# Two changes at once in a fused graph network and expert layer: half-block TensorE rounds in layer 0, a front end spread over more than a round in layer 1

## Chip, cores and metric

The kernel runs on one core of one Trainium2 chip. The metric is the device time of one launch in microseconds (us), lower is better. The engines are TensorE (PE; its weight loads are listed as PEld), VectorE (DVE), ScalarE (ACT), GpSimd (POOL) and SyncE (SP).

## The reference, cut to what matters

There are 6250 nodes with 256 features, 206,250 edges of 8 types sorted by target, and 5 node types. `_rgcn_conv` is a graph convolution: a mean per target and edge type over the sources' rows, weights per type from 4 bases, a root weight and a bias. Two of them follow each other, then a linear map chosen by the node's type, and a mixture of 8 experts of which two count.

```python
def _rgcn_conv(x, edge_index, edge_type, basis, comp, root, bias):
    W = jnp.einsum('rb,bde->rde', comp, basis)
    h = jnp.einsum('nd,rde->nre', x, W)
    msg = h[src, edge_type]
    seg = dst * R + edge_type
    sums = jax.ops.segment_sum(msg, seg, num_segments=n * R)
    cnt = jax.ops.segment_sum(jnp.ones((msg.shape[0],)), seg, num_segments=n * R)
    mean = sums / jnp.maximum(cnt, 1.0)[:, None]
    return mean.reshape(n, R, -1).sum(axis=1) + x @ root + bias
...
x = x + gnn(layernorm(x))            # conv, relu, conv, relu, linear by node type
xn = layernorm(x) * gamma + beta     # experts
w = softmax of the two largest of xn @ Wr + br, spread over 8 experts
y = sum over e of w[e] * (gelu(xn @ W1[e] + b1[e]) @ W2[e] + b2[e])
return x + y
```

## The kernel before

The nodes form 98 blocks of 64, two to a pair (49 pairs). A block has 64 nodes x 8 types = 512 sums, one PSUM bank wide, for each half of the 256 features (`S[0]`, `S[1]`) and for the counts (`C`). Its edges form 18 tiles of 128 edges; the last is gathered by POOL only where a block needs it, and PE always runs all 18. A tile touches 64 neighbouring sums, `COLS`, at a column that is only known at run time.

POOL's `gathers` fetches a tile with one indirect DMA (L556) into `slot[:, k]`, 18 slots, one for each tile of a block. It waits at each third tile (`RUN`) until PE has used the three slots of the block before (`used`). So POOL can be up to a block ahead.

PE's `Block.tile` makes one-hot products. In layer 0 one matmul adds the counts (L1224) and six add the three bf16 parts of two feature halves (L1228); in layer 1 only the six. Columns are packed four to a word of 6-bit fields; PE's sequencer loads a word into a register for each four tiles (`off`, four words per block) and shifts and masks it. Tile 0 and tile 17 have fixed columns. A value load gives the count that the 18th tile's gather has to reach (`last_count`). The first matmul of a block on a bank starts it, the last stops it.

In layer 0 PE's loop runs over the 98 blocks (L1395). After a block DVE's `scale` takes the counts (L927), inverts them (L928) and multiplies both banks (two products, L934); the next block waits for that (`sc_ready`), since there is one set of banks. DVE then mixes the types by the 4 bases (L902, 32 operations per pair). After an even block PE transforms the pair before (L1256, L1260, 40 matmuls), after an odd one it turns it and makes layer 1's root term (L1269, L1274, 10 matmuls).

In layer 1 PE's loop runs over pairs p = 2 to 48, 47 rounds (L1416). A round of `dense` runs three pairs at a time: the 8 experts of pair r = p-2 (`ups` L1311, GELU on ACT L689, `downs` L1324, `expert` on DVE L1011), the front end of q = p-1 (`transform`, `typed` L1288 to L1291 with DVE L977, layer norm, `turn_normed` L1297, `logits`) and the tiles of both blocks of p, woven in one by one. The front end begins after downs(4) and ends with the round; the router's top two (`margin`, `route`) follow at the head of the next. ACT's order per round is tanh, gelu 0 to 3, the copy of `wfT`, gelu 4 and 5, relu, gelu 6, the first deviation of the layer norm, gelu 7, the second, `xnT`; it has five table loads of some 1.28 us.

The order on every engine is written out by hand; between engines only semaphores count.

Of the kernel before, what the change touches and what calls it, by code (L numbers as in the profile page):

```python
# [11 lines left out]
I32 = mybir.dt.int32  # L12
# [38 lines left out]
WORDS = (TILES - 2) // FIELDS  # L51
# [17 lines left out]
def build(nc, x, src, dst, etype, ntype, basis0, comp0, root0, bias0, basis1, comp1, root1, bias1,  # L69
          lin_w, lin_b, gamma, beta, Wr, br, W1, b1, W2, b2, out):  # L70
    with ExitStack() as ctx:
# [66 lines left out]
        xnT = sb("xnT", [P, HALVES, P], F32)  # L138
        lg = sb("lg", [P, EXPERTS], F32)
# [4 lines left out]
        wfull = sb("wfull", [P, 2, EXPERTS], F32)  # L144
# [66 lines left out]
        last_count = sb("last_count", [1, 2, BLOCKS], I32)  # L211
# [52 lines left out]
        used = {k: sem(f"used{k}") for k in range(RUN - 1, TILES, RUN)}  # L264
        hot_ready = sem("hot_ready")
# [20 lines left out]
        xnT_done = sem("xnT_done")  # L286
        lg_done = sem("lg_done")
# [30 lines left out]
        def summed(eng, G, h, back=0):  # L318

            eng.wait_ge(used[TILES - 1], G * 2 + (START + h + 1 - back))  # L320
# [15 lines left out]
        def _(sp):  # L336
# [3 lines left out]
            for q in (sc_ready, relu_done, rest_done, b2_added, mid_done, lo_done, znT_done, lin_acc, feat_saved, *used.values()):  # L340
                sp.sem_inc(q, START)
            for i, a in enumerate((dst, etype, src)):
                sp.dma_start(raw[:, i, :], a.rearrange("(p c) -> p c", p=EROWS)).then_inc(raw_in[i], 16)
# [73 lines left out]
            def load_edges(h, G, p):  # L417
                summed(sp, G, h, back=2)
# [39 lines left out]
            for h in range(2):  # L458
                load_edges(h, 0, 0)
# [14 lines left out]
            def first_layer(p):  # L474
                for h in range(2):
                    load_edges(h, p, p)
                store_inv(p - 1)
# [29 lines left out]
            for h in range(2):  # L507
                load_edges(h, PAIRS, 0)
                load_inv(h, PAIRS, 0)
            with sp.Fori(1, PAIRS) as p:  # L510
                for h in range(2):
                    load_edges(h, p + PAIRS, p)
                    load_inv(h, p + PAIRS, p)
# [6 lines left out]
        def _(gp):  # L520
# [7 lines left out]
            gp.memset(ones_b[:, :], 1.0)  # L528
            gp.memset(eps_col[:, :], EPS)
# [25 lines left out]
            def gather(layer, h, k):  # L555
                gp.indirect_dma_start(out=slot[:, k, :], out_offset=None, in_=table[layer],  # L556
                                      in_offset=bass.IndirectOffsetOnAxis(ap=idx[:, h, k:k + 1], axis=0)).then_inc(gathered[k], 16)

            def gathers(layer, G):
                blocks = [gp.snap(G * 2 + (START + h)) for h in range(2)]  # L560
                for h in range(2):
                    n = blocks[h]
                    gp.wait_ge(idx_in[h], G * 48 + 48)
                    for k in range(TILES):
                        if k % RUN == 0:

                            gp.wait_ge(used[k + RUN - 1], n)
                            plain()
                        if k < TILES - 1:
                            gather(layer, h, k)  # L570

                    with gp.If(gp.value_load(last_tile[0:1, bass.ds((G - layer * PAIRS) * 2 + h, 1)], min_val=0,
                                             max_val=1)):
                        gather(layer, h, TILES - 1)
# [33 lines left out]
            with gp.Else():  # L608
                with gp.Fori(0, PAIRS) as p:
# [7 lines left out]
        def _(act_):  # L617
# [79 lines left out]
            def dense(q=None, r=None, n=P):  # L697
                if r is not None:
                    act_.wait_ge(margin_done, r + 1)
                    sc.activation(soft[:, 1:2], soft[:, 0:1], ACT.Tanh, scale=0.5).then_inc(tanh_done, 1)  # L700
                    for e in range(4):
                        gelu(r, e)
                    act_.wait_ge(wfT_ps, r + 1)
                    sc.activation(wfT[:, :], T2[0:EXPERTS, 256:256 + P], ACT.Copy).then_inc(wfT_done, 1)
                    for e in range(4, 6):
                        gelu(r, e)
                if q is not None:
                    relu(1, q + PAIRS, q)
                if r is not None:
                    gelu(r, 6)  # L710
                if q is not None:
                    deviation(q, 0)
                if r is not None:
                    gelu(r, 7)
                if q is not None:
                    deviation(q, 1)
                    act_.wait_ge(znT_done, START + q + 1)
                    for k in range(HALVES):
                        last = sc.activation(xnT[:, k, :], T2[:, k * P:(k + 1) * P], ACT.Identity,
                                             bias=beta_sb[:, k:k + 1], scale=gamma_sb[:, k:k + 1])  # L720
                    last.then_inc(xnT_done, 1)
# [4 lines left out]
            dense(q=0)  # L726
            with act_.Fori(2, PAIRS) as p:
                dense(q=p - 1, r=p - 2)
            dense(q=PAIRS - 1, r=PAIRS - 2)
# [5 lines left out]
        def _(dve):  # L735
# [75 lines left out]
            field = base[:, 1:TILES - 1].rearrange("p (w j) -> p w j", j=FIELDS)  # L811
            ch.link(v.tensor_copy(word, field[:, :, FIELDS - 1]))
            for j in range(FIELDS - 2, -1, -1):
                ch.link(v.scalar_tensor_tensor(out=word, in0=word, scalar=float(1 << FIELD), in1=field[:, :, j],
                                               op0=ALU.mult, op1=ALU.add))
# [30 lines left out]
            ch.link(v.tensor_scalar(last_count[:, 0, :], C[0:1, 2 * P:2 * P + BLOCKS], 16.0, None, ALU.mult))  # L846

            v.tensor_scalar(last_count[:, 1, :], C[0:1, 2 * P:2 * P + BLOCKS],
# [602 lines left out]
```

## Time and profile before

| | |
|---|---|
| median of 3 runs | 5975.96 us (5974.23 to 5999.19) |
| profiled execution | 5968.31 us |
| its span, first to last instruction | 5966.5 us |
| mean granted clock of TensorE | 0.771 |
| layer 0, blocks | from 179 to some 2810 us |
| layer 1, loop of 47 rounds | from some 3018 to 5903 us |
| busy over the span | PE 70%, DVE 50%, POOL 55%, ACT 17% |

Busy shares over the whole span are a mean of two stages that have different limits, so the stages are read one by one. Times of matmuls are modelled, and register, branch and semaphore instructions are not counted as busy. "<-issue" behind an idle time means that the engine waited for nothing that the profile shows.

### The profile page before, as it was taken

The page shows a single profiled execution, that of the slowest core. Times are in us where ns is not written, and L with a number is a line of the kernel's source. Part 1 is how long each engine was busy: PE and PEld are TensorE (multiplying, and loading weights), DVE is VectorE, ACT ScalarE, POOL GpSimd, SP SyncE. Part 2 cuts the span into 40 slices and gives each one's busy share as a digit, 9 for nine tenths or more (in the row PEclk, how much of TensorE's full clock was granted, in tenths as well). Part 3 has the DMA queues.
Part 4 walks back from the last instruction along what each step waited for, and adds up shares of the span by engine and source line. Part 5 has one row for each costly group of instructions (what it writes and reads, how often), then busy time and mean ns, then how long its engine had stood idle before and what let it go on. Part 6 is the DMA issues. An engine that isn't in the chain of part 4 may idle for free.

```text
span 5966.5 us, 119596 instructions
## 1 busy us (share of the span) xinstructions
PE 4193.9 (70%) x38119; PEld 3490.1 (58%) x38120; DVE 2996.3 (50%) x6579; ACT 996.3 (17%) x2518; POOL 3286.9 (55%) x3374
## 2 busy tenths in 40 slices
PE   1355555655565555655488888888888888888888
PEld 1244444444444444444377777777777777777777
DVE  5355455555555555555345445455454554544544
ACT  3000000000000000000023223232222322322223
POOL 0566666666666666664655555555555555555551
PEclk9955555555555555555699999999999999999999
DMA  4455444444444444443544444444444444444441
GB/s 147 148 152 152 139 130 132 126 133 129 131 131 130 127 131 131 130 132 101 141 122 120 122 121 123 121 119 122 124 118 122 120 122 122 123 121 121 114 125 43
DMA packets 344658, 749.04 MB, mean 126 GB/s; under 512 B 128323, under 2 KB 167806, under 8 KB 344430
## 3 DMA queue, kind: packets, MB, share of 16 engines
q0 software_dynamic: 215040, 662.09, 39.6%
q1 hardware_dynamic: 115510, 70.49, 4.4%
q10 hardware_dynamic: 14076, 16.04, 0.7%
q8 instruction: 19, 0.31, 0.0%
q14 instruction: 13, 0.11, 0.0%
HBM read 719.00 MB, written 29.35 MB: 125 GB/s over the span
## 4 chain that ended last, share of the span: by engine, by line
PE 46%; issue 26%; another core or an unknown queue 10%; DVE 10%; ACT 5%; DMA 1%; POOL 1%; DVEq 0%; SPq 0%; ACTq 0%; POOLq 0%
PE bank L1228 13%; PE bank L1324 10%; PE bank L1311 9%; PE bank L1260 5%; PE bank L1224 5%; DVE scaled L934 2%; DVE mixed L902 2%; ACT act L689 2%; ACT L689 2%; ACT L695 1%; PE bank L1288 1%; PE bank L1289 1%; DVE inv L928 1%; PE bank L1256 1%
## 5 line engine op out<-in xcount | busy, mean ns | idle before, releaser
L556 POOL DMA_INDIRECT slot<-table,idx x3354 | 3281.2, 978 | 2527.0 <-issue 1037.2
L1228 PE MATMUL bank<-hot,slot 128*128 (+1 forms) x21168 | 1525.0, 215 | 581.6 <-issue 551.7
L1228 PEld LDWEIGHTS bank<-hot,slot 128*128 128x128 bf16 x21168 | 1184.2, 110 | 846.5 <-issue 718.7
L1311 PE MATMUL bank<-xnT,ffn_w 128*128 128x128 f32 x6272 | 904.4, 289 | 61.1 <-issue 33.0
L1324 PE MATMUL bank<-ffn_w,act 128*128 128x256 f32 x3136 | 897.8, 417 | 47.5 <-ACT act L689 44.0
L1224 PE MATMUL bank<-hot,ones_b 128*128 x1764 | 401.9, 228 | 626.0 <-issue 427.6
L1311 PEld LDWEIGHTS bank<-xnT,ffn_w 128*128 128x128 f32 x6272 | 782.6, 196 | 88.3 <-issue 80.5
L1224 PEld LDWEIGHTS bank<-hot,ones_b 128*128 128x128 bf16 x1764 | 183.0, 104 | 871.5 <-issue 798.5
L1324 PEld LDWEIGHTS bank<-ffn_w,act 128*128 128x128 f32 x3136 | 576.8, 202 | 131.4 <-ACT act L689 49.2
L927 DVE TENSOR_SCALAR inv<-bank 128x512 f32<-128x512 f32 x98 | 67.8, 691 | 1137.8 <-PE bank L1228 626.8
L902 DVE SCALAR_TENSOR_TENSOR mixed<-scaled,comp_sb,mixed 128x256 f32<-128x256 f32 x1372 | 574.1, 481 | 12.2
L902 DVE SCALAR_TENSOR_TENSOR mixed<-scaled,small,mixed 128x256 f32<-128x256 f32 x1372 | 573.9, 481 | 12.2
L689 ACT ACTIVATE act<-bank,small 128x128 f32<-128x128 f32 x1568 | 440.7, 369 | 827.9 <-PE bank L1311 422.4
L934 DVE TENSOR_TENSOR scaled<-bank,inv 128x512 f32<-128x512 f32 x392 | 377.0, 1038 | 334.5 <-remote 265.2
L1260 PE MATMUL bank<-mixed,basis_sb 128*128 128x128 f32 x3136 | 483.0, 309 | 24.9 <-issue 22.9
L1260 PEld LDWEIGHTS bank<-mixed,basis_sb 128*128 128x128 f32 x3136 | 459.1, 225 | 35.3 <-issue 32.3
L1011 DVE SCALAR_TENSOR_TENSOR o<-bank,wfull,o 128x256 f32<-128x256 f32 x343 | 163.8, 477 | 483.1 <-PE bank L1324 254.2
L1288 PE MATMUL bank<-linw_sb,hcur 128*128 128x256 f32 x490 | 213.3, 525 | 174.0 <-DVE x L977 148.9
L928 DVE RECIPROCAL inv<-inv 128x512 f32<-128x512 f32 x98 | 328.6, 3353 | 3.3
L918 DVE TENSOR_TENSOR hot<-iota_b,rel 128x1152 bf16<-128x1152 bf16 x196 | 264.5, 1351 | 28.6 <-issue 18.0
L663 ACT ACTIVATE hcur<-bank,small 128x128 f32<-128x128 f32 x98 | 30.6, 363 | 1464.2 <-remote 1238.3
L1288 PEld LDWEIGHTS bank<-linw_sb,hcur 128*128 128x128 f32 x490 | 94.2, 240 | 183.3 <-DVE x L977 157.2
(147 smaller groups left out, 2318.2 us busy)
## 6 DMA issues: line engine op xcount, KB each, us to landing
slot<-table,idx POOLq DMA_INDIRECT x3354
inv<-inv_d SPq DMA_DIRECT2D x98, 256.0 KB
table<-ffn_w SPq DMA_DIRECT2D x7, 1344.0 KB, 6.0
table<-parts ACTq DMA_DIRECT2D x49, 192.0 KB
ffn_w<-in_L_ffn_W_dram SPq DMA_DIRECT2D x16, 512.0 KB
xcur<-in_x_dram SPq DMA_DIRECT2D x48, 128.0 KB
out_dram<-o ACTq DMA_DIRECT2D x48, 128.0 KB
ffn_w<-in_x_dram SPq DMA_DIRECT2D x6, 896.0 KB, 9.2
```

The lines of the kernel that those rows point to most:

```text
L556: gp.indirect_dma_start(out=slot[:, k, :], out_offset=None, in_=table[layer], in_offset=bass.IndirectOffsetOnAxis(ap=idx[:, h, k:k + 1], a ...
L689: last = sc.activation(act[:, e % 2, c, :], HP[e % 2][:, c * P:(c + 1) * P], ACT.Gelu, bias=b1_sb[:, e * HCH + c:e * HCH + c + 1])
L902: ins = v.scalar_tensor_tensor(out=mixed[:, b, :, :], in0=scaled[:, :, r, :], scalar=s, in1=mixed[:, b, :, :], op0=ALU.mult, op1=ALU.add)
L918: v.tensor_tensor(hot[:, h, :, :], iota_b[:, :].unsqueeze(1).broadcast_to([P, TILES, COLS]), rel[:, h, :].unsqueeze(2).broadcast_to([P, TI ...
L928: ch.link(v.reciprocal(iv, iv))
L934: last = v.tensor_tensor(scaled[:, k, :, h * BD:(h + 1) * BD].rearrange("p r n -> p n r"), S[k][:, :].rearrange("p (n r) -> p n r", r=R), ...
L1224: t.matmul(C[:, at], ones_b[:, :], oh, start=(k == 0), stop=(k == TILES - 1), skip_group_check=True)
L1228: last = t.matmul(S[f][:, at], slot[:, k, q * D + f * P:q * D + (f + 1) * P], oh, start=(k == 0 and q == 0), stop=(k == TILES - 1 and q == ...
L1260: last = t.matmul(T[:, o_ * P:(o_ + 1) * P], basis_sb[:, b, k, o_ * P:(o_ + 1) * P], mixed[:, b, k, :], start=(layer == 1 and n == 1), sto ...
L1288: t.matmul(Y, hcur[:, 0, :], linw_sb[:, j, 0, :], start=True, stop=False)
L1311: last = t.matmul(HP[e % 2][:, c * P:(c + 1) * P], w1_sb[:, e, k, c * P:(c + 1) * P], xnT[:, k, :], start=(k == 0), stop=(k == HALVES - 1))
L1324: last = t.matmul(YP[e % 2][:, 0:D], act[:, e % 2, c, :], w2_sb[:, e, c, :], start=(c == 0), stop=(c == HCH - 1))
```

## The change

In layer 0 PE's loop has 196 iterations, one for each half block of 9 tiles. The 9 tiles use fixed slots (`slot[:, 0:9]`), with semaphores of their own (`landed`, `landed_last`, `freed`), so POOL can be 9 tiles ahead. The column words are packed by half: three words for each half block, with all columns dynamic. At a block's first half three matmuls of one zero column start the three banks, and all others add to them. Each half loads the count that `landed_last` has to reach; one gather into slot 9, made once, lifts that count above zero. The transform follows after the second half of an even block and the turn after that of an odd one. POOL waits for all slots ahead of layer 1, which keeps 18 slots.

In layer 1 a round works on four pairs: experts of r = p-2, front end of a = p-1, the second block of y = p, the first block of x = p+1. The front end comes early: transform after ups(1), typed after downs(1), `turn_normed` after ups(4), logits after downs(3). The normed rows go to a new buffer `xnext`, which ACT copies to `xnT` at the end of the round; the router's result waits in `wfull[:, 2]` and is taken at the end (`take_weights`). The loop has 46 rounds, with one more round ahead of it.

```diff
 # POOL
+                            if layer == 0:
+                                gp.wait_ge(freed[j + RUN - 1], p * 4 + (START + 2 * h + half))
...
+                                gather(0, h, k, j, landed[j])
...
+                gather(0, 0, 0, HALF, landed_last)
                 with gp.Fori(0, PAIRS) as p:
                     gathers(0, p)
                 gp.wait_ge(parts_out, 16 * PAIRS)
-                with gp.Fori(PAIRS, 2 * PAIRS) as p:
+                for q in freed.values():
+                    gp.wait_ge(q, START + 2 * BLOCKS)
+                with gp.Fori(0, PAIRS) as p:
                     gathers(1, p)
 # PE, layer 0
+            def half_block(m):
+                n = m >> 1
+                pe.wait_ge(sc_ready, n + START)
+                pe.wait_ge(hot_ready, n + 1)
+                with pe.If((m & 1) == 0):
+                    for z in (C, *S):
+                        t.matmul(z[:, 0:1], ones_b[:, :], zero_b[:, :], start=True, stop=False, skip_group_check=True)
+                part = bass.ds(m & 3, 1)
+                full = pe.snap(m * 16 + 16, min_val=16)
+                for j in range(HALF):
+                    if j % FIELDS == 0:
+                        word = word_register(part, j // FIELDS)
+                    at = columns(word, j % FIELDS)
+                    oh = hot_halves[:, part, j, :]
+                    pe.wait_ge(landed[j], full if j < HALF - 1 else n * 16 + 16)
+                    if j == HALF - 1:
+                        pe.wait_ge(landed_last, pe.value_load(last_half[:, :, :].rearrange("a n f -> a (n f)")[
+                            0:1, bass.ds(m, 1)], min_val=16, max_val=32 * BLOCKS))
+                    t.matmul(C[:, at], ones_b[:, :], oh, start=False, stop=(j == HALF - 1), skip_group_check=True)
...
+                    if j % RUN == RUN - 1:
+                        last.then_inc(freed[j], 1)
...
-                with pe.Fori(0, BLOCKS) as n:
-                    Block(0, n).more(TILES)
-                    with pe.If(n > 1):
-                        p = ((n >> 1) - 1).with_bounds(min_val=0, max_val=PAIRS - 2)
-                        with pe.If((n & 1) == 0):
+                with pe.Fori(0, 2 * BLOCKS) as m:
+                    half_block(m)
+                    with pe.If(m > 3):
+                        p = ((m >> 2) - 1).with_bounds(min_val=0, max_val=PAIRS - 2)
+                        with pe.If((m & 3) == 1):
                             transform(0, p, p)
-                        with pe.Else():
+                        with pe.If((m & 3) == 3):
                             turn(p)
 # PE, layer 1: the new order of a round
                 ups(0)
+                more = open_block(y, 1)
+                ups(1, (1, 2))
+                if a is not None:
+                    transform(1, a + PAIRS, a)
+                downs(0, (1, 1))
+                ups(2, (1, 1))
+                downs(1, (1, 1))
                 for j in range(TYPES + 1):
+                    if a is not None:
+                        typed(a, j, r)
                     if j < TYPES:
                         more(1)
+                ups(3, (1, 1))
+                downs(2, (1, 1))
+                ups(4)
...
+                    turn_normed(a)
+                downs(3)
...
+                    logits(a)
+                more = open_block(x, 0)
+                ups(5, (1, 2))
+                downs(4, (1, 2))
+                ups(6, (1, 2))
...
+                downs(5, (1, 2))
                 ups(7, (1, 1))
...
+                downs(6, (1, 1))
+                downs(7, (1, 1))
 # ACT: new order gelu 0, gelu 1, relu, gelu 2, both deviations, gelu 3, xnext, gelu 4, tanh, gelu 5, gelu 6, wfT, gelu 7
+                    act_.wait_ge(xnext_done, a + 1)
+                    sc.activation(xnT[:, :, :], xnext[:, :, :], ACT.Copy).then_inc(xnT_done, 1)
 # PE
             def up(r, e, half):
+                if half == 0 and e == 0:
+                    pe.wait_ge(xnT_done, r + 1)
 # DVE: new order one-hots of x, root and masks, expert 0, 1, typed, expert 2, scale of y, mixes 0 to 3, margin,
 # mixes 4 to 7, expert 3, route, then
+                    for e, (first, last_) in ((4, (8, 16)), (5, (16, 24)), (6, (24, MIXES))):
...
+                    if x is not None:
+                        plain(3)
+                        one_hots(1, 1, x + PAIRS)
+                        scale(1, 0, x + PAIRS, x)
                     if r is not None:
                         expert(r, 7)
+                    if a is not None:
+                        take_weights(a)
```

## Rows read from the trace of the kernel before

**Rows 1.** Windows: start:end, length, each engine's busy us (instructions), PEclk, DMA share, GB/s.

```profile
300.00:2640.00 2340.00, 1383.22 (x13245) 1073.51 (x13246) 1242.00 (x1979) 62.26 (x175) 1487.65 (x1499) 0.56 0.47 134
3018.00:5903.00 2885.00, 2461.14 (x21875) 2133.99 (x21873) 1435.45 (x3912) 831.67 (x2093) 1505.40 (x1562) 0.93 0.43 120
1024.40:1031.00 6.60, 5.46 (x63) 3.95 (x63) 0.00 (x0) 0.21 (x1) 4.72 (x5) 0.50 0.41 113
1031.00:1038.00 7.00, 2.49 (x21) 1.63 (x21) 0.00 (x0) 0.00 (x0) 3.78 (x4) 0.50 0.47 132
2843.00:2857.00 14.00, 5.61 (x67) 3.88 (x68) 0.00 (x0) 0.00 (x0) 10.64 (x12) 0.50 0.58 158
2857.00:2873.00 16.00, 1.96 (x10) 0.93 (x10) 0.00 (x0) 0.00 (x0) 9.48 (x11) 0.50 0.50 142
```

**Rows 2.** Groups by line, 1000 to 2400 us, layer 0: count, busy, mean; idle before, releasers.

```profile
L556 POOL DMA_INDIRECT slot<-table,idx x896 | 887.2, 990 | 516.2 <-issue 244.8 <-remote 192.0 <-PE bank L1228 79.4
...
L1228 PE MATMUL bank<-hot,slot 128*128 x5667 | 488.0, 232 | 228.6 <-issue 227.9
...
L1224 PE MATMUL bank<-hot,ones_b 128*128 x944 | 215.2, 228 | 321.0 <-issue 238.1 <-DVE scaled L934 74.6
```

**Rows 3.** Timeline around one block of layer 0: start, length, instruction, idle before it.

```profile
1012.42 0.69 DVE L927 TENSOR_SCALAR inv<-bank 128x512 f32<-128x512 f32 x1 [2.50 <-PE bank L1228]
...
1016.53 1.94 DVE L934 TENSOR_TENSOR scaled<-bank,inv 128x512 f32<-128x512 f32 x2
...
1018.86 0.20 PE L1224 MATMUL bank<-hot,ones_b 128*128 x1 [0.28 <-issue]
...
1024.98 0.94 POOL L556 DMA_INDIRECT slot<-table,idx  x1 [2.01 <-PE bank L1228]
...
1026.59 0.23 PE L1224 MATMUL bank<-hot,ones_b 128*128 x1
...
1027.21 0.23 PE L1224 MATMUL bank<-hot,ones_b 128*128 x1
...
1028.23 0.23 PE L1224 MATMUL bank<-hot,ones_b 128*128 x1 [0.42 <-issue]
```

**Rows 4.** Timeline at the end of a run of gathers, straight code of layer 1.

```profile
2868.59 0.95 POOL L556 DMA_INDIRECT slot<-table,idx  x1 [0.30 <-issue]
...
2871.14 0.21 PE L1228 MATMUL bank<-hot,slot 128*128 128x64 bf16 x1 [2.58 <-issue]
...
2873.26 0.93 PE L1228 MATMUL bank<-hot,slot 128*128 128x64 bf16 x14 [0.50 <-issue]
```

**Rows 5.** Groups by line, 3000 to 5800 us, layer 1's loop.

```profile
L556 POOL DMA_INDIRECT slot<-table,idx x1536 | 1480.6, 964 | 1319.4 <-PE bank L1228 541.8 <-remote 402.5 <-issue 374.3
...
L1311 PE MATMUL bank<-xnT,ffn_w 128*128 128x128 f32 x5744 | 831.4, 289 | 57.3 <-issue 31.5 <-DVE hot L918 23.5 <-DVE scaled L934 0.2
...
L1324 PE MATMUL bank<-ffn_w,act 128*128 128x256 f32 x2874 | 829.7, 419 | 44.5 <-ACT act L689 41.0 <-issue 3.3
...
L1228 PE MATMUL bank<-hot,slot 128*128 128x64 bf16 x9684 | 550.1, 197 | 53.6 <-issue 50.7 <-DVE o L1011 1.1
...
L1288 PE MATMUL bank<-linw_sb,hcur 128*128 128x256 f32 x450 | 198.7, 531 | 169.2 <-DVE x L977 147.2 <-issue 21.4
...
L1297 PE MATMUL bank<-ident,zn 128*128 128x128 f32 x90 | 21.0, 317 | 75.9 <-DVE zn L958 63.8 <-issue 12.1
```

**Rows 6.** Timeline of PE in one round of layer 1: four downs, twice.

```profile
4012.25 1.11 PE L1324 MATMUL bank<-ffn_w,act 128*128 128x256 f32 x4
...
4039.80 1.72 PE L1324 MATMUL bank<-ffn_w,act 128*128 128x256 f32 x4
```

**Rows 7.** DMA queues, 300 to 2640 us: packets, MB, share of 16 engines.

```profile
q0 software_dynamic: 95943, 294.84, 44.7%
q1 hardware_dynamic: 31064, 9.15, 1.8%
q10 hardware_dynamic: 6336, 8.65, 1.0%
```

More of the change, by code:

```diff
@@ L50 @@
 FIELDS, FIELD = 4, 6
-WORDS = (TILES - 2) // FIELDS
+HALF = TILES // 2
+HWORDS = -(-HALF // FIELDS)
+WORDS = 2 * HWORDS
 class Chain:
@@ L316, in build, with summed @@
         sums_in = [sem(f"sums_in{i}") for i in range(2)]
-        def summed(eng, G, h, back=0):
-            eng.wait_ge(used[TILES - 1], G * 2 + (START + h + 1 - back))
+        def summed(eng, layer, G, h, back=0):
+            if layer == 1:
+                eng.wait_ge(used[TILES - 1], (G - PAIRS) * 2 + (2 * START + h + 1 - back))
+            elif not isinstance(G, int) or G > 0 or h >= back:
+                eng.wait_ge(freed[HALF - 1], G * 4 + (START + 2 * (h + 1 - back)))
         def is_general(eng):
@@ L415, in plain, with load_edges @@
                 sp.sem_inc(sp_waited, 1)
-            def load_edges(h, G, p):
-                summed(sp, G, h, back=2)
+            def load_edges(layer, h, G, p):
+                summed(sp, layer, G, h, back=2)
                 plain()
@@ L707, in dense @@
[L707 to L713, printed above, removed]
-                    gelu(r, 7)
[L715 to L721, printed above, removed]
+                    gelu(r, 7)
@@ L922, in scale @@
             def scale(layer, h, G, p):
-                summed(dve, G, h)
+                summed(dve, layer, G, h)
                 iv = inv[:, h, :]
@@ L1061, in body @@
                     if r is not None:
-                        route(r)
-                    for e, (first, last_) in enumerate(((0, 12), (12, 20), (20, 28), (28, MIXES))):
-                        if q is not None:
-                            mix_bases(1, q + PAIRS, first, last_)
+                        expert(r, 2)
+                    if y is not None:
+                        scale(1, 1, y + PAIRS, y)
+                        mix_bases(1, y + PAIRS, 0, 4)
+                    if a is not None:
+                        margin(a)
@@ new lines, in columns @@
+            def columns(word, field):
+                col = bass.RuntimeValue.of_register_unchecked(word, min_val=0, max_val=1 << 27)
+                col = (col >> (FIELD * field)) & (SLOTS - R)
+                return bass.ds(col.with_bounds(min_val=0, max_val=TOP), COLS)
+            off_words = off[:, :, :].rearrange("a h (f w) -> a (h f) w", f=2)
+            hot_halves = hot[:, :, :, :].rearrange("p h (f j) c -> p (h f) j c", f=2)
+            def half_block(m):
[17 more added lines that the diff above has]
+                    t.matmul(C[:, at], ones_b[:, :], oh, start=False, stop=(j == HALF - 1), skip_group_check=True)
+                    for f in range(HALVES):
+                        for q in range(PARTS):
+                            last = t.matmul(S[f][:, at], slot[:, j, q * D + f * P:q * D + (f + 1) * P], oh,
+                                            start=False, stop=(j == HALF - 1 and q == PARTS - 1),
+                                            skip_group_check=True)
+                    if j % RUN == RUN - 1:
+                        last.then_inc(freed[j], 1)
```

313 lines of the change are left out of this document (172 added, 141 removed).

## The prediction

> **What bounds the kernel now.** I read the table of windows first, because the kernel has two stages with different limits. Between 300 and 2640 us (layer 0) PE is busy 1383 of 2340 us and POOL 1488; between 3018 and 5903 us, which the 47 rounds of layer 1's loop fill, PE is busy 2461 of 2885 us and POOL 1505 [rows 1]. So neither engine is full in layer 0, and in layer 1 PE is near its end but 424 us short, 9 us of each 61.4 us round.
>
> Next the size of a block. Layer 0 issues 18 x 7 matmuls per block, and 40 (transform) and 10 (turn) per pair: 151 per block. 13,245 matmuls in 2340 us make 87.7 blocks of 26.7 us, with 1499 / 87.7 = 17.1 gathers each [rows 1]. The groups by line give a gather 0.990 us [rows 2], and the timeline 0.30 us ahead of the next [rows 4], so POOL needs 17.1 x 1.29 = 22.0 us of a block; the other 4.7 us it stands still.
>
> Why does PE not run faster while POOL still has tiles ahead of it? The timeline of a block shows two known terms: counts complete at 1012.42, reciprocal, two products, first matmul of the next block at 1018.86, 6.4 us in which the sums can't be added to (one set of banks); and tiles at 0.62 us each (1026.59, 1027.21), or 1.02 us where a column word is loaded (1027.21 to 1028.23), so a load costs 0.40 [rows 3]. Seventeen intervals at 0.62 and five loads would be 12.5 us, with the tail 19 us. The other 7 are "issue" time: 228 us ahead of 5667 sums, and 238 ahead of the counts [rows 2].
>
> That "issue" time has a pattern, seen best in code without a loop. Back-to-back gathers run from before 2843 to 2869.5 us. PE executes 67 matmuls and 68 weight loads in the first 14 us, then only 10 and 10 in the next 16 [rows 1]; single matmuls stand 0.7 to 2.6 us apart, until 2873.26, after the gathers had paused, when 14 follow at once [rows 4]. In layer 0 a run of gathers begins at 1024.98: 63 matmuls and 63 loads pass in 6.6 us, then 21 in 7 us [rows 1, 3]. So PE gets some 126 to 135 instructions per uninterrupted run of gathers, and is then starved until POOL pauses, for 2.01 us ahead of the run at 1024.98 [rows 3]. This gives a rule of thumb: period = POOL's own time + (PE's instructions / 130) x 2 us. Layer 0: 22.0 + 302 / 130 x 2 = 26.7, as observed. Layer 1: 1536 gathers in 2800 us are 33.7 per round, at 0.964 + 0.30 us 42.6 us [rows 5]; 2 x 21,875 / 47 = 931 instructions add 14.3: 56.9, below the 61.4 observed, so there other waits still count. The rule is a fit; why gathers starve PE, no row tells.
>
> In layer 1 PE's named waits in 2800 us (45.6 rounds) are: typed matmuls on DVE 147.2, the normed transpose on DVE 63.8, downs on GELU 41.0 [rows 5]: 252 us, 5.5 per round. "Issue" ahead of the sums and the ups is 50.7 + 31.5, 1.8 per round [rows 5]. After such gaps the clock is lower: four downs take 1.11 us in one place and 1.72 in another shortly after a gap [rows 6]. A mean granted clock of 0.93 over the loop [rows 1], made of the levels 0.5 and 1.0 (1.2 and 2.4 GHz), means 14% of the time at the lower, 8.6 us of a round, of which half, 4.3 us, would be extra if all of it were work; I take 3, since part of it is gap.
>
> **Part one: layer 0 in half blocks.** Removed: nothing that computes. The 18 tiles, their 126 matmuls, the scale and the transform remain, and the single set of banks keeps the 6.4 us. Added per block: two more word loads (six instead of four) and one more value load, 3 x 0.40 = 1.2 us [rows 3]; three one-column matmuls that clear the flags, at most the 0.22 us of one matmul each [rows 2], 0.6 us; a second loop head and branch, now in the middle of the block and not under DVE's scale. No row shows a branch alone; from the end of the scale (1016.53 + 1.94) to the next block's first matmul is 0.39 us with its wait [rows 3], so I take 0.4 for the second head, with 1.3 (three such) as the upper end for its four tests. Sum: 2.2 us, at most 3.1. Moved: POOL waits on nine slots, not 18, so it can be 9 tiles ahead: 9 x 1.29 = 11.6 us, more than the 6.4 us in which PE frees nothing. Depth alone should cost nothing; if that cover were gone, a late tile would cost PE one gather, 1.3 us. One priming gather (1.3 us) and POOL's wait at the change of layer until all tiles are summed (three gathers late, 3.9 us) are 5 us once.
>
> How much of the 2.2 us shows? PE's starved time ends when POOL pauses, and POOL's pauses are its slack: PE that takes longer per tile lets POOL catch up and pause sooner. By the rule of thumb only the instructions count: three matmuls with their loads, 308 for 302, +0.1 us; if the sequencer's own instructions count too (some 60 more on some 390 per block, counted in the code), 15% of 4.7, +0.7. Below: if shorter runs feed PE without starving, 4.7 goes and 2.1 comes, -2.6. Above: nothing is hidden, +3.1. I take +0.3, near the rule that fits the rows: +30 us over 98 blocks, with -255 and +300 as ends.
>
> **Part two: layer 1's front end spread.** The tiles per round, experts and typed matmuls stay. For PE, typed follows downs(1), and DVE reaches it right after expert 1, no longer behind eight mixes, scale and expert 5; the normed transpose has ups(3), downs(2) and ups(4) between it and typed; the first downs wait behind ups(1), three tiles and the transform. So the three named waits lose their causes: -5.5. The half-clock time that follows them may go too: -3. Added: one copy 128x256 on ACT per round against one table load less, both off PE's path as ACT is busy 832 of 2885 us [rows 1]; a wait of the first up on this copy, queued behind it all ups, but the copy follows GELU 7, which the last downs need anyway. What is late next: DVE's tail (mixes 8 to 32, experts 4 to 7, one-hot, scale) ahead of the next round's front end; DVE is busy 1435 / 47 = 30.5 us of a round [rows 1], so it has room, but its order is fixed: if the front end comes to stand behind that tail, a scale of 1.94 us [rows 3] shows on PE.
>
> Against this, POOL. With PE faster, POOL's pauses shrink, and by the rule of thumb a round can't be under about 57. I take -5.5 plus 2.0 of new starvation (one more pause), -3.5 per round: -165 us over 47. Ends: -8.5 (waits and half clock gone, no new starvation), -400; and +1 (what PE wins is starved away, and the first up meets the copy), +47.
>
> **Sum.** 5968.3 (profiled; span 5966.5) + 30 - 165 + 5 = 5838, say 5840. The median of the runs, 5976, is 8 us (0.13%) above the profiled one, so the forecast stands for either. 0.5%, 30 us, is about what a measurement of this kernel can tell from no change.
>
> **The rivals.**
> - Both parts pay: starvation doesn't grow and the clock comes back in layer 1 (-400), layer 0 at +30: 5600. For: PE's ideal work there is 2461 / 47 = 52.4 us [rows 1]. Against: starvation was there wherever gathers ran long. Chance 0.17.
> - Other side: layer 0's added sequencer work is fully exposed, +3.1 x 98 = +300, layer 1 -165: 6105. Place: the second loop head and the loads in mid-block. It decides from +1.7 us per block (165 / 98). For: a tile's 7 matmuls at the pace of the 14 that passed in 0.93 us would need 0.47 [rows 4], and take 0.62 [rows 3], so the sequencer, not the array, sets the pace. Against: 4.7 us of slack. Chance 0.22, of which 0.05 for a jump back that itself costs more than the 0.39 us above, by the 1.7 that decides. The Trainium skill ("Runtime: NRT & Kernel Launch", Instruction fetch mechanics) has a rule of that kind: a taken branch to a target outside the current two-page window must first fetch the page, which speaks against jumping back twice as often. The queues in 300 to 2640 us, with 88 jumps back, show software and hardware DMA and no instruction packet [rows 7], so this trace doesn't bear the rule out.
> - The change does not do what it says: layer 1's waits go, and starvation or the late DVE takes their place, 0 to +1 per round: 5968 + 30 + 5 = 6005, up to 6050. For: POOL's need plus pauses, 56.9, is only 4.5 us below the round. Against: the waits that go are on DVE and ACT, not on POOL. Chance 0.12.
> - The forecast, 5700 to 5950 by itself: 0.49.
>
> **How the numbers follow.** Faster: 0.17 plus most of 0.49: 0.64. Slower: 0.22 and a part of the third: 0.25. Same 0.11. The range from 5600 to 6100 leaves out the far ends of the first two rivals.
>
> **What would show it.** Layer 0 block period near 27.0 us with 0.40 us gaps at six word loads; POOL's "PE" idle larger than now. Layer 1 round near 58 us; typed and transpose waits under 1 us per round; "issue" ahead of sums and ups up from 1.8 to some 4 us. The prediction is wrong if the block period moves by over 1.7 us either way, or if a new named wait of over 3 us per round stands in layer 1: the first up on the copy, or the transform on the mixes.

## The result and the profile after

The changed kernel takes 6327.59 us (median of 10 runs, 6308.20 to 6337.45) against 5976.37 for the kernel before beside it: 1.0571 times as long, 95% interval 1.0550 to 1.0592. The forecast was 5840, range 5600 to 6100. The profiled execution has a span of 6308.1 us, granted clock 0.746.

Both parts lost. The last reciprocal of layer 0 starts at 3089.6 us, before at 2802.7: 287 us later. From there to PE's last matmul it is 3213.5 us for 3158.5: 55 more. Per block and per round, measured in the traces as the mean distance of two reciprocals, and of two executions of the router's index search:

```
                     block of layer 0   round of layer 1
before                    26.63               62.4
after                     29.75               63.5
```

A block costs 3.12 us more, so 97 distances of blocks come to some 303 us. Layer 0 ends only 287 us later, since its first reciprocal comes 18 us earlier (205.1 us for 223.1). With 18 free slots the kernel before starts with 21 gathers in a row, and PE makes nine matmuls in the 16.6 us up to 204.4; with nine slots POOL pauses after 13 gathers.

The windows of the changed kernel, with the columns of [rows 1]: layer 0, then layer 1's loop. PE's busy time per block is that of before (15.5 us for 15.7); the time over which it is stretched is longer.

```profile
300.00:2900.00 2600.00, 1356.17 (x13500) 1078.58 (x13500) 1233.76 (x1977) 62.29 (x175) 1467.12 (x1493) 0.56 0.43 120
3300.00:6190.00 2890.00, 2465.05 (x21529) 2117.84 (x21530) 1426.52 (x3848) 707.01 (x2008) 1547.80 (x1559) 0.93 0.42 119
```

The groups by line of layer 0, 1000 to 2400 us. Ahead of the sums (L1281) "issue" is 11.6 us where it was 227.9 [rows 2]: the starved trickle inside a tile is gone. Ahead of a tile's first matmul (L1278) it has grown from 238.1 to 330.8, and 88.5 us of waits for gathers have come. The wait for the scale, now ahead of the clearing matmuls (L1266), is 174.3 us where it was 74.6. The window holds 52.6 blocks before and 47.1 now.

```profile
L571 POOL DMA_INDIRECT slot<-table,idx x802 | 784.5, 978 | 616.9 <-PE bank L1281 253.0 <-issue 211.7 <-remote 152.2
...
L1281 PE MATMUL bank<-hot,slot 128*128 x5076 | 402.2, 233 | 12.4 <-issue 11.6
...
L1278 PE MATMUL bank<-hot,ones_b 128*128 x846 | 194.3, 230 | 429.6 <-issue 330.8 <-DMA slot<-table,idx 88.5
...
L1266 PE MATMUL bank<-zero_b,ones_b 128*128 128x1 bf16 x141 | 10.9, 168 | 184.7 <-DVE scaled L976 174.3 <-issue 10.3
```

The timeline of one block shows where. The first half runs from 1009.69; its ninth tile comes 1.93 us after the eighth (1014.31 to 1016.24), the tenth 2.87 us after that, at 1019.11; the medians over 80 blocks are 1.92 and 2.88. That is the sequencer: a word and a value load, then the loop's head. POOL stood still for 5.70 us until 1012.31, with all nine slots full, and so the last tiles wait for gathers (1025.14, 1027.38).

```profile
1008.66 0.23 PE L1266 MATMUL bank<-zero_b,ones_b 128*128 128x1 bf16 x3 [7.70 <-DVE scaled L976]
...
1009.69 0.23 PE L1278 MATMUL bank<-hot,ones_b 128*128 x1 [0.79 <-issue]
...
1012.31 1.15 POOL L571 DMA_INDIRECT slot<-table,idx  x1 [5.70 <-PE bank L1281]
...
1014.31 0.23 PE L1278 MATMUL bank<-hot,ones_b 128*128 x1
...
1016.24 0.23 PE L1278 MATMUL bank<-hot,ones_b 128*128 x1 [1.33 <-issue]
...
1019.11 0.23 PE L1278 MATMUL bank<-hot,ones_b 128*128 x1 [2.28 <-issue]
...
1025.14 0.23 PE L1278 MATMUL bank<-hot,ones_b 128*128 x1 [1.94 <-DMA slot<-table,idx]
...
1027.38 0.23 PE L1278 MATMUL bank<-hot,ones_b 128*128 x1 [1.64 <-DMA slot<-table,idx]
```

A second thing stands in the same trace. The last sums of an odd block end at 1058.1; DVE, idle for 25 us, and SP, which wait for the semaphore that these matmuls raise, both start only at 1062.4 and 1062.8, 1.7 us and more after POOL's run of eight gathers ended at 1060.6. It is no single case. From a block's last sum to DVE's start, with DVE free, it takes 3.7 us on average for odd blocks and 0.7 for even ones; in the kernel before it took 1.1 and 0.8.

```profile
1057.63 0.48 PE L1281 MATMUL bank<-hot,slot 128*128 x6
...
1059.69 0.95 POOL L571 DMA_INDIRECT slot<-table,idx  x1 [0.30 <-issue]
...
1062.36 0.69 DVE L969 TENSOR_SCALAR inv<-bank 128x512 f32<-128x512 f32 x1 [25.07 <-remote]
...
1062.76 0.34 SPq L459 DMA_DIRECT2D idx<-idx_d  x1
```

Layer 1's loop by line, 3300 to 6100 us. The waits named in the forecast have shrunk or gone (in brackets what they were in [rows 5]): typed on DVE 11.4 us (147.2), the transpose 1.2 in all (75.9), downs on GELU 25.3 (41.0). In their place stand "issue" ahead of ups, downs and sums, 23.3 + 93.1 + 105.8 us in 2800 us, 5.0 per round where it was 1.9, and two new waits, logits on `xnext` 81.3 and ups on the scale 53.4, 3.1 per round.

```profile
L1404 PE MATMUL bank<-xnT,ffn_w 128*128 128x128 f32 x5649 | 889.7, 308 | 77.2 <-DVE scaled L976 53.4 <-issue 23.3
...
L1417 PE MATMUL bank<-ffn_w,act 128*128 128x256 f32 x2832 | 830.7, 415 | 120.2 <-issue 93.1 <-ACT act L715 25.3
...
L1317 PE MATMUL bank<-hot,slot 128*128 128x64 bf16 x9522 | 563.4, 198 | 107.4 <-issue 105.8
...
L1377 PE MATMUL bank<-linw_sb,hcur 128*128 128x256 f32 x440 | 150.4, 423 | 16.8 <-DVE x L1019 11.4 <-issue 4.8
...
L1386 PE MATMUL bank<-ident,zn 128*128 128x128 f32 x90 | 18.6, 289 | 1.2 <-issue 0.8
...
L1394 PE MATMUL bank<-wr_sb,xnext 128*128 128x8 f32 x176 | 29.5, 276 | 81.3 <-ACT xnext L741 81.3
```

### The profile page after: what moved, and what is told of

It is laid out like the page before. It is cut to its first block, busy times and chain, and to the rows that moved or that the text cites. A ratio compares the mean times of both kernels' runs of the same rounds, so it can differ in the third digit from the quotient of the medians.

```text
span 6308.1 us, 123617 instructions
## 1 busy us (share of the span) xinstructions
PE 4213.0 (67%) x38413; PEld 3518.4 (56%) x38414; DVE 3005.2 (48%) x6582; ACT 882.3 (14%) x2470; POOL 3319.5 (53%) x3376
## 4 chain that ended last, share of the span: by engine, by line
PE 36%; another core or an unknown queue 24%; DVE 17%; issue 17%; ACT 2%; DMA 2%; POOL 1%; DVEq 0%; SPq 0%; POOLq 0%; ACTq 0%
PE bank L1417 10%; PE bank L1404 10%; DVE mixed L944 6%; PE bank L1317 5%; DVE inv L970 4%; PE bank L1349 3%; DVE scaled L976 2%; PE bank L1377 2%; PE bank L1378 2%; DVE hot L960 1%; POOL slot L571 1%; PE bank L1281 1%; DVE inv L969 1%; PE bank L1278 1%
## 5 line engine op out<-in xcount | busy, mean ns | idle before, releaser
L1404 PE MATMUL bank<-xnT,ffn_w 128*128 128x128 f32 x6272 | 975.3, 306 | 82.9 <-DVE scaled L976 56.6
L1278 PE MATMUL bank<-hot,ones_b 128*128 x1764 | 404.3, 229 | 922.4 <-issue 671.7
L1417 PE MATMUL bank<-ffn_w,act 128*128 128x256 f32 x3136 | 911.7, 414 | 124.9 <-issue 95.7
L1404 PEld LDWEIGHTS bank<-xnT,ffn_w 128*128 128x128 f32 x6272 | 851.5, 212 | 118.1 <-DVE scaled L976 63.2
L1281 PE MATMUL bank<-hot,slot 128*128 x10584 | 834.0, 232 | 21.9 <-issue 20.8
L1278 PEld LDWEIGHTS bank<-hot,ones_b 128*128 128x128 bf16 x1764 | 182.2, 103 | 1179.8 <-issue 1121.7
L1317 PEld LDWEIGHTS bank<-hot,slot 128*128 128x128 bf16 x10584 | 566.9, 103 | 389.5 <-issue 252.2
L1317 PE MATMUL bank<-hot,slot 128*128 128x64 bf16 x10584 | 641.0, 200 | 196.7 <-issue 174.3
L1281 PEld LDWEIGHTS bank<-hot,slot 128*128 128x128 bf16 x10584 | 603.7, 118 | 33.4 <-issue 28.9
L944 DVE SCALAR_TENSOR_TENSOR mixed<-scaled,small,mixed 128x256 f32<-128x256 f32 x1372 | 573.9, 481 | 12.2
L1349 PE MATMUL bank<-mixed,basis_sb 128*128 128x128 f32 x3136 | 483.7, 310 | 56.7 <-issue 52.6
L1266 PE MATMUL bank<-zero_b,ones_b 128*128 128x1 bf16 x294 | 23.2, 168 | 393.0 <-DVE scaled L976 350.1
```

Source lines behind the costliest of these rows:

```text
L944: ins = v.scalar_tensor_tensor(out=mixed[:, b, :, :], in0=scaled[:, :, r, :], scalar=s, in1=mixed[:, b, :, :], op0=ALU.mult, op1=ALU.add)
L1278: t.matmul(C[:, at], ones_b[:, :], oh, start=False, stop=(j == HALF - 1), skip_group_check=True)
L1281: last = t.matmul(S[f][:, at], slot[:, j, q * D + f * P:q * D + (f + 1) * P], oh, start=False, stop=(j == HALF - 1 and q == PARTS - 1), sk ...
L1317: last = t.matmul(S[f][:, at], slot[:, k, q * D + f * P:q * D + (f + 1) * P], hot[:, self.h, k, :], start=(k == 0 and q == 0), stop=(k == ...
L1349: last = t.matmul(T[:, o_ * P:(o_ + 1) * P], basis_sb[:, b, k, o_ * P:(o_ + 1) * P], mixed[:, b, k, :], start=(layer == 1 and n == 1), sto ...
L1404: last = t.matmul(HP[e % 2][:, c * P:(c + 1) * P], w1_sb[:, e, k, c * P:(c + 1) * P], xnT[:, k, :], start=(k == 0), stop=(k == HALVES - 1))
```

## The experiments

Times are medians; the ratio is to the kernel before on the same chip. Blocks and rounds are measured as above.

```
run                  us      ratio [95%]             block   round
l0_alone           6277.91  1.0497 [1.0461, 1.0534]  29.70   62.8
l1_alone           6030.98  1.0072 [1.0042, 1.0101]  26.61   63.9
nine_slots         6057.10  1.0132 [1.0095, 1.0168]  27.70   62.2
free_each          6133.27  1.0253 [1.0218, 1.0288]  27.78   63.5
no_value_load      6236.08  1.0446 [1.0417, 1.0476]  29.05   63.1
narrow_gather      5966.13  0.9992 [0.9977, 1.0007]  26.65   62.1
pause_both         7283.85  1.2202 [1.2172, 1.2231]  35.06   72.2
pause_l1           6453.90  1.0814 [1.0783, 1.0845]  26.63   71.6
one_by_one_before  6098.66  1.0194 [1.0155, 1.0233]  27.56   63.2
one_by_one_l1      6042.62  1.0100 [1.0069, 1.0131]  27.47   61.6
one_by_one_after   6036.14  1.0099 [1.0067, 1.0131]  27.88   61.2
third_before       4691.80  0.7854 [0.7830, 0.7879]  20.48   49.6
third_after        4959.89  0.8303 [0.8277, 0.8329]  23.83   48.1
hybrid             5953.30  0.9969 [0.9953, 0.9985]  26.59   61.8
```

**Which part.** `l0_alone` is the changed kernel with layer 1's edits undone, `l1_alone` the kernel before with these edits alone; the diff above is cut between them.

> Only the half-block round of layer 0, layer 1 as before. The trace of the changed kernel gives layer 0 some 280 us more (block 29.7 for 26.8 us) and layer 1 some 70 more. If the two parts don't touch each other, this run takes some 6255 us (+280). Rival: layer 0's loss comes only with the other part (shared buffers, order of the code): near 5970.

> Only layer 1's front end spread over more than a round, layer 0 as before. If the parts are independent: some 6040 us (+70), round 63.4 for 61.9 us. Rival, my forecast for this part: 5805 (-165). Second rival: the 9-slot layer is what costs layer 1 its time too (a worse start), then no difference, 5970.

+297 and +50 us, together 348 of the 351 of both: the parts hardly touch each other.

**Depth.** `nine_slots` keeps layer 0's loop over whole blocks (simplified; PE reads the same slots, and POOL waits for the last block ahead of layer 1):

```diff
-                gp.indirect_dma_start(out=slot[:, k, :], ...
+                gp.indirect_dma_start(out=slot[:, k % 9 if layer == 0 else k, :], ...
...
-                            gp.wait_ge(used[k + RUN - 1], n)
+                            if layer == 1: gp.wait_ge(used[k + RUN - 1], n)
+                            elif k >= 9: gp.wait_ge(used[k - 9 + RUN - 1], gp.snap(n + 1))
+                            else: gp.wait_ge(used[k + 9 + RUN - 1], n)
...
```

> The kernel before with nine slots in layer 0: its own loop over whole blocks, tile k in slot k mod 9, the second nine gathers wait for the first nine tiles of the same block. Theory depth: POOL fills nine slots during the scale, stands still, and PE then waits for gathers that come too late; most of the 280 us come with this alone, 6150 to 6260. Rival, the forecast's own step (depth costs nothing, the sequencer's added work costs): 5970. In between: the shares of the two.

+1.07 us per block, a third of the loss. Depth costs, but less than expected. In its trace, 1000 to 2400 us, PE waits 263.9 us for gathers, 5.2 per block, and 155.6 for the scale, 3.1 per block where it was 1.4; "issue" ahead of sums and counts falls from 8.9 to 3.9 us per block.

`free_each` is the changed kernel with `freed` raised after each tile:

```diff
-                        if k % RUN == 0:
-                            if layer == 0:
-                                gp.wait_ge(freed[j + RUN - 1], ...)
+                        if layer == 0:
+                            gp.wait_ge(freed[j], ...)
...
-                    if j % RUN == RUN - 1:
-                        last.then_inc(freed[j], 1)
+                    last.then_inc(freed[j], 1)
```

> The changed kernel with each of layer 0's nine slots freed by itself after its tile, not three at a time. Theory depth: POOL may start two tiles (1.2 us) earlier after a scale, twice per pair, so some 0.6 to 1.2 us per block less, 60 to 120 us less than the changed kernel's 6328. Rival (sequencer work): no change, or slower by the added waits on POOL.

1.97 us per block less, more than depth alone had cost: with nine slots it matters when a slot is freed.

**The sequencer.** `no_value_load` gathers layer 0's 18th tile always (POOL's test for it goes too):

```diff
-                    pe.wait_ge(landed[j], full if j < HALF - 1 else n * 16 + 16)
-                    if j == HALF - 1:
-                        pe.wait_ge(landed_last, pe.value_load(last_half[...]))
+                    pe.wait_ge(landed[j], full)
...
```

> The changed kernel without the value load in each half block: POOL gathers the 18th tile of layer 0 always, so the ninth wait of a half is like the other eight. Theory: the load costs PE's sequencer 0.9 us twice per block, fully exposed; POOL pays 0.9 gathers more (1.2 us), of which its pauses hide a part: 50 to 150 us less than the changed kernel's 6328. Rival (POOL's depth is all that counts): 1.2 us more per block, 6440.

The eighth to ninth tile falls from 1.92 to 1.07 us, so a value load is 0.85, and the block by 0.70 although POOL gathers more. The step into the second half stays 2.88.

**What holds PE up.** `narrow_gather` reads a third of the bytes, and PE multiplies the same part three times:

```diff
-                ...out=slot[:, k, :], out_offset=None, in_=table[layer],
+                ...out=slot[:, k, 0:D], out_offset=None, in_=table[layer].rearrange("n (q d) -> (n q) d", q=PARTS),
...
-                                            slot[:, k, q * D + f * P:q * D + (f + 1) * P], oh,
+                                            slot[:, k, f * P:(f + 1) * P], oh,
```

> The kernel before with gathers of a third of the bytes (256 of 768 columns per row, and not the right ones; PE multiplies the same part three times), the same number of gathers and descriptors. If the bytes moved hold PE up, 'issue' and the late signals go, and the block falls towards 22 to 24 us: 5600 to 5700. If it is the issuing of gathers, nothing changes but the gathers' own time: 5900 to 5970.

No change clear of noise. The gathers' queue moves a third of the bytes in half as many packets (columns and window of [rows 7], where it had 95943 and 294.84 MB), and "issue" ahead of sums and counts is 429.7 us in 1000 to 2400 us where it was 466.0. So it is neither the bytes nor the packets.

```profile
q0 software_dynamic: 47917, 98.26, 14.7%
```

`pause_both` and `pause_l1` make POOL wait for its own gather after each third:

```diff
+                        if layer in LAYERS and k % 3 == 2 and k < TILES - 1:
+                            gp.wait_ge(gathered[k], gp.snap(n * 16, min_val=16))
```

> The kernel before; after each third gather POOL waits until that gather has landed (some 1.2 us), in both layers, so no run of gathers is longer than three. Theory: PE's signals (increments of semaphores) and then PE itself are held up while gathers run back to back for over some 3 us. Then PE's 'issue' time in layer 0 (some 6 us per block) nearly goes, and a signal arrives at once; the block itself becomes POOL's, 22.0 + 5.7 x 1.2 = 28.8 for 26.6 us, and layer 1's round 44 + 11.7 x 1.2 = 58 or less than the 62.4 of now: 5970 + 215 - 200 = some 5985. Rival: the hold-ups have nothing to do with the runs of gathers: 'issue' stays and the pauses come on top, 6300 or more.

> Layer 1's front end spread, layer 0 as before, and POOL's pause after each third gather in layer 1 alone. Theory (PE is starved and its signals come late in runs of gathers, which takes what the new order wins): the round falls from 63.9 to some 58, bound by POOL: 6031 - 47 x 6 = 5750. Rival (the new order's own waits, on the scale and on xnext, set the round): 6030 or slower.

The pauses were 2.9 us and not 1.2, a figure that came from no row, so POOL bounds everything and both totals miss. The mechanism still shows: in layer 0 of `pause_both` "issue" ahead of the sums is nothing, where [rows 2] had 227.9, and 52.7 ahead of the counts, where it was 238.1. PE now waits mostly for gathers (636.9 us), so this run alone would not prove that PE is no longer held up.

```profile
L556 POOL DMA_INDIRECT slot<-table,idx x682 | 660.1, 968 | 739.8 <-DMA slot<-table,idx 577.9 <-issue 161.9
...
L1230 PE MATMUL bank<-hot,slot 128*128 x4320 | 334.0, 230 | 0.0
...
L1226 PE MATMUL bank<-hot,ones_b 128*128 x720 | 163.6, 227 | 802.3 <-DMA slot<-table,idx 636.9 <-DVE scaled L936 104.9 <-issue 52.7
```

The same in signals. For each third tile in layer 0 (75 blocks) I took from the trace when its last matmul ended and when the semaphore it raises changed, where the trace has both (422 to 449 of 450). The last two columns go by what POOL did at the matmul's end:

```
run            mean delay   over 1 us   POOL paused or run under 1 us   run of 3 us or more
before            2.39 us      55%          0.17 us                         5.02 us
after             1.22         31%          0.10                            3.41
narrow_gather     2.29         50%          0.15                            5.15
pause_both        0.32         10%          0.14                            1.83 (7 cases)
third_after       0.01          0%          0.01                            none
```

The longest delay in the kernel before is 12.2 us. It is no mere matter of records: POOL, which waits for that semaphore, is idle from 2060.6 us and goes on at 2063.7, 0.8 us after the change.

**Freeing one by one in both layers** (`RUN = 1` in place of 3, on three kernels):

> The kernel before with RUN = 1: each slot is freed after its own tile, in both layers, and POOL waits for each. Theory: in layer 1 POOL is ahead by all 18 slots, so it then gathers one tile for each tile of PE, 1.7 us apart, in place of runs of six; runs stay short, PE's 'issue' time (1.9 us per round) and the late signals go: round 62.4 to some 59, -150 us. Layer 0, where POOL needs 22 of 26.6 us, keeps its runs: within 1 us per block. Total some 5830. Rival (runs of six don't matter in layer 1): 5970.

> Layer 1's front end spread, layer 0's order as before, RUN = 1 in both layers. Theory: what the new order wins was taken by starvation and late signals (issue 4.9 us per round, waits on PE's signals); with short runs the round goes from 63.9 to 56 or 57: some 5690. Rival (the new order's own chain sets 63): as the run before it or slower.

> The changed kernel with RUN = 1 in both layers. The one for layer 0 alone took 6133; theory: layer 1 wins here what it wins in the run before this, some 7 us per round: 5800. Rival: 6133.

The kernel before loses by it in both layers (27.56, 63.2), the new order of layer 1 wins 2.3 us per round (61.6, and 61.2 with the half blocks). My theory that runs would get short was wrong for the first: its runs in layer 1 still reach eight gathers (3.4 on average where they were 4.6).

**Without most gathers.** `third_before` and `third_after` issue one gather for three tiles; all three multiply its slot (the gather of the 18th tile and POOL's test for it go too):

```diff
-                        if k < TILES - 1:
+                        if k % 3 == 0:
                             gather(layer, h, k)
...
-                    pe.wait_ge(gathered[k], full)
+                    pe.wait_ge(gathered[k // 3 * 3], full)
...
```

> The kernel before with one gather for each three tiles in both layers (the other two tiles multiply the same slot, so sums are not the reference's); PE's, DVE's and ACT's instructions stay. POOL then needs a third of its time. Theory: layer 0's block falls from 26.6 to its own 11.8 + 8.4, some 20.5 us; layer 1's round from 62.4 to 58 to 60, since its own waits (5.5 us) stay. Total 5968 - 600 - 150 = some 5220. Rival (PE's stalls are its own): a block of 25 or more.

> The same cut in the changed kernel. Theory: the half-block round has 4.0 us more between its tiles and 1.0 more ahead of them, so a block of some 25.5 us against 20.5; layer 1's new order without the gathers' hold-ups: 53 to 55 us per round, 4 to 6 less than the order before. Total some 5400. Rival A: the order's own chain holds, 62 or more. Rival B: the half block costs nothing by itself (depth and late gathers only): 20 to 21.

This settles most. Layer 0: 20.48 against 23.83 us, so the half block costs 3.35 by itself. What the two thirds of the gathers cost, by hold-ups, late signals and late tiles together, is 6.15 us per block in the kernel before (26.63 - 20.48) and 5.92 in the changed one. Layer 1: 49.6 against 48.1; I had expected 4 to 6 between them. In the kernel before, run like this, typed matmuls wait 0.0 us for DVE (147.2 in [rows 5], with its order unchanged). DVE itself is no faster: one of its products on the typed matmuls' results takes 484 ns and one of its mixes 481 in both. What is left in 1700 us are 35.4 us of the downs' wait for GELU, 1.0 per round where it was 0.9, and 25.4 of the transpose's, 0.7 where it was 1.4:

```profile
L1320 PE MATMUL bank<-ffn_w,act 128*128 128x256 f32 x2192 | 587.1, 395 | 35.4 <-ACT act L685 35.4
...
L1224 PE MATMUL bank<-hot,slot 128*128 128x64 bf16 x7413 | 389.3, 193 | 0.0
...
L1284 PE MATMUL bank<-linw_sb,hcur 128*128 128x256 f32 x345 | 117.1, 421 | 0.0
...
L1293 PE MATMUL bank<-ident,zn 128*128 128x128 f32 x68 | 14.9, 301 | 25.4 <-DVE zn L954 25.4
```

Its window (columns of [rows 1]) has PE busy 2121 of 2200 us at a granted clock of 1.00, not 0.93:

```profile
2400.00:4600.00 2200.00, 2121.30 (x21000) 1902.16 (x20999) 1353.39 (x3709) 792.59 (x1996) 510.03 (x530) 1.00 0.23 64
```

In the changed kernel, run like this, the three waits are nil and a wait of 16.1 us for the scale is left:

```profile
L1398 PE MATMUL bank<-xnT,ffn_w 128*128 128x128 f32 x4528 | 628.9, 284 | 16.1 <-DVE scaled L970 16.1
...
L1411 PE MATMUL bank<-ffn_w,act 128*128 128x256 f32 x2265 | 612.1, 395 | 0.0
...
L1371 PE MATMUL bank<-linw_sb,hcur 128*128 128x256 f32 x350 | 118.7, 421 | 0.0
...
L1380 PE MATMUL bank<-ident,zn 128*128 128x128 f32 x70 | 13.4, 273 | 0.0
```

**A version from the parts that won.** `hybrid` is `one_by_one_l1` with POOL waiting at each third tile in layer 0:

```diff
-                        if k % RUN == 0:
-                            gp.wait_ge(used[k + RUN - 1], n)
+                        if layer == 1 or k % 3 == 0:
+                            gp.wait_ge(used[k + (2 if layer == 0 else 0)], n)
```

> Layer 0 as before (18 slots, POOL waits at each third), the front end spread in layer 1 with slots freed one by one there: put together from the runs so far, block 26.6 and round 61.6, 5957; faster than before by 0.3% at most. If freeing at each tile costs PE in layer 0, 6000.

5953.30 us, 0.31% faster than the kernel before, interval 0.15 to 0.47%: it beats the kernel before and the changed one, the first by little.

## Why the prediction was wrong

Three steps failed: the size of layer 0's added work, the slack that was to hide it, and the cause of layer 1's waits.

**Layer 0, the size of the added work.** The step that failed first is "Sum: 2.2 us". With the gathers out of the way, the distances between tiles sum to 15.83 us per block in `third_after` and 12.29 in `third_before`, and from the scale's end to the first tile it is 1.28 for 0.35: 4.5 us. Loads I had nearly right: two words more 0.86, less the 0.2 that the first word now costs elsewhere, and two value loads of 0.8 to 0.85 for one of 0.5. The loop's head I had at 0.4: into the second half it takes 2.88, of which a tile is 0.60 and a word 0.43, so 1.85; with the 0.93 ahead of the block, clearing included, 2.8. My price came from the gap at a block's start; most of the head had probably run under DVE's scale there. The block grows by only 3.35, since in `third_before` DVE is still busy for 2.5 us after the last sum of each second block, so that there DVE and not PE sets the pace.

**Layer 0, what hides it.** "POOL's pauses are its slack" and with it +0.3, "near the rule that fits the rows", failed outright: the gathers cost 5.92 us per block beside the added work and 6.15 without it, so next to nothing was hidden. That +3.12 equals the upper end, "nothing is hidden, +3.1", is luck in part, since PE's added work is 4.5 and not 3.1. "Issue" ahead of the sums did go, 4.1 us per block, yet waits for gathers (1.9 us per block) and a longer wait for the scale (3.7 for 1.4) came in its place; the second goes with the late signals above. "Depth alone should cost nothing" was wrong by 1.07 us. Nine gathers do last longer than the scale, but the sum left out the three tiles and the signal that come before a slot is free: in the timeline above PE starts at 1009.69, and POOL stands still until 1012.31. It also left out the late signal to DVE, which `nine_slots` has too (3.2 us after odd blocks).

**Layer 1, the waits.** "So the three named waits lose their causes: -5.5" took the order to be the cause. The waits went (by 215 us of 252 in 2800), and the round grew by 1.1. In `third_before` the wait of typed on DVE, 3.3 us per round, is gone with the old order in place, and half of the transpose's; only the downs' wait for GELU, some 1 us, stays. The new order by itself is worth 1.5 us. The cause of the rest is the gathers, and with them PE's late signals. From the end of a typed matmul to the change of its semaphore it takes 1.6 us on average in layer 1 of the kernel before and 0.02 in `third_before`. For an expert's ups it is 1.1 us in the kernel before, 1.8 in the changed one, 0.01 and 0.02 in the two runs with a third of the gathers.

The new wait on `xnext`, 1.8 us per round, is of the same kind: ACT, idle, starts it 2.9 us after the last normed transpose, in `third_after` 0.04 us after it, and there the logits wait 0.0. The wait for the scale, 1.2 us per round, was named in the forecast as a risk; 0.5 of it stays in `third_after`.

**Layer 1, the starvation.** The forecast named it, with +2.0; it is +3.1 ("issue" 1.9 to 5.0), and 3.1 of new waits come on top. What gathers cost a round is 12.8 us before (62.4 - 49.6) and 15.4 after (63.5 - 48.1). The denser order loses more to them. Part of this is no waiting: PE's busy time per round, by the windows, is 53.2 us before and 54.2 after, 47.8 and 47.7 with a third of the gathers. So 5.4 of the 12.8 us and 6.5 of the 15.4 are matmuls that take longer; this goes with the granted clock, below.

**The clock.** 0.93 before, 0.93 after: the 3 us of half speed did not come back. It came back, at 1.00, in `third_before` and `third_after`, where PE runs nearly without gaps; a downs matmul takes 395 ns there and 419 in [rows 5].

**The jump back.** Into the second half it costs some 1.85 us with its tests. The queues of the changed kernel from 300 to 2900 us, 87 blocks with two jumps back each, show no instruction packet, though the profile counts 36 over the whole run:

```profile
q0 software_dynamic: 95599, 293.76, 40.1%
q1 hardware_dynamic: 30918, 9.14, 1.6%
q10 hardware_dynamic: 6336, 8.65, 0.9%
```

So the direction is that of the Trainium skill's rule ("Runtime: NRT & Kernel Launch", Instruction fetch mechanics: a taken branch out of the window first fetches a page), but the fetch it names is not in this trace.

**Open.** That the gathers hold up PE's signals and then PE is shown by the two runs with a third of them, and that it isn't the bytes by `narrow_gather`. Nor is it instructions fetched late in layer 0: its window has no instruction packet [rows 7], and PE is starved in it. Which part of issuing a gather does it stays open. A pause shorter than 2.9 us was not tried. Of the new order's 1.1 us in layer 1, the split between starvation and late signals isn't settled: freeing slots one by one takes 2.3 us off the round, and the wait on `xnext` falls in it from 2.1 to 0.2 us, but other waits change as well.

## What to carry to other kernels

A wait that the profile puts down to an engine's order can be a late signal: before reordering, compare when the work ended with when the waiting engine started, and take the suspected disturber away once. Price the second pass through a loop's head where nothing covers it, not where it is hidden. A slot buffer must cover the stretch in which nothing is freed plus the tiles and the signal ahead of the first release.

## What the runs showed of the hardware

In layer 0 PE's increments of semaphores come within 0.01 to 0.17 us on average while POOL rests or has just begun. Once gathers have followed each other for 3 us, they come 3.4 us late on average in the changed kernel and 5.0 in the kernel before, at most 12.2. Two thirds of the gathers cost 6 us of a block's 26.6 and 13 us of a round's 62.4, late tiles and, in the round, slower matmuls included. Waiting for one's own gather costs POOL 2.9 us from the end of its instruction (`pause_both`). In mid-block a loop's head with four tests and a jump back costs PE 1.85 us, a value load at a computed address 0.85 (`no_value_load`; 0.78 in `third_after`), a word load 0.43.
